# Subject matrices gathered for each tile, 32x32 matmuls, and no arithmetic on GpSimd

## What was changed

- The eight products and the selectors go. GpSimd gathers, for each tile, the raw W0 (transposed) and W1 of its four samples into WSEL (128 partitions x 64) by an indirect DMA. VectorE adds the identity to W1 (`second_layers`), and TensorE computes W0(I + W1) + (I + W1) for each sample with matmuls of 32x32 into the diagonal blocks of a PSUM area that was set to zero once. ScalarE copies the block diagonal matrix to SBUF.
- The rotation tables and all weight rests are computed by VectorE. V1M is made by ScalarE, in four copies with a scale for each partition, in one buffer in place of two.
- The MLP's weights are laid out by slice f of 128 hidden columns (gate, up, their low-rank part, down), loaded, split and waited for slice by slice. Their loads start once BROW has been loaded. The slices' rests 3 to 7 are computed inside the first MLP tiles.
- The mixed tiles rotate through three PSUM banks, and QR has four buffers. The block table is turned by TensorE before it goes to DRAM, so BROW is read in another order. More of the probability copies in the first four attention tiles are ScalarE's.

```diff
+FCOLS = 9 * P
+def piece(f):
+    return slice(0 if f == 0 else W_F + FCOLS * f, WCOLS if f == NF - 1 else W_F + FCOLS * (f + 1))
...
-                if i == 1:
+                if i == 3:
                     sp.dma_start(LATER[:].rearrange("p a i w -> p (a i w)"), later).then_inc(s_later, 16)
-            for i in range(NPIECE):
-                cols = slice(PIECE * i, PIECE * i + PIECE)
+            sp.wait_ge(s_kvm, 1)
+            sp.dma_start(valid, KVM[:]).then_inc(s_kvd, 16)
+            sp.wait_ge(s_brow, 16)
+            for i in range(NF):
+                cols = piece(i)
                 sp.dma_start(WRAW[:, cols], wmlp[:, cols]).then_inc(s_raw[i], 16)
...
@@ gpsimd
-            def select(i):
-                g.tensor_tensor(SEL[i % 2][:], LM[:, :, cols].unsqueeze(3).broadcast_to([P, 2, NQ, T]),
-                                cc(C_I32, T).unsqueeze(1).unsqueeze(2).broadcast_to([P, 2, NQ, T]), ALU.mult).then_inc(s_selg, 1)
...
+            def subject(n):
+                g.indirect_dma_start(WSEL[:, n, :], None, layers, bass.IndirectOffsetOnAxis(SIDX[:, n:n + 1], 0)).then_inc(s_wsel[n // 2], 16)
...
-            def rest_piece(i):
-                pool.wait_ge(s_wh, i + 1)
-                g.tensor_tensor(WR[:, cols], WRAW[:, cols], WH[:, cols].bitcast(F32), ALU.subtract).then_inc(s_wrp, 1)
-            def part_v(k):
-                pool.wait_ge(s_new[k % SQ], 16 * (QB + 1) * (k // SQ + 1))
-                wait(pool, s_av, k - 1)
-                g.tensor_tensor(V1M[k % 2][:], KV1[k % SQ][:, P:KV].unsqueeze(1).broadcast_to([P, QB, P]),
-                                cc(C_BLK, QB).unsqueeze(2).broadcast_to([P, QB, P]), ALU.mult).then_inc(s_vm, 1)
...
+            pool.wait_ge(s_sidx, 1)
+            subject(0)
+            subject(1)
+            window_blocks()
+            for n in range(2, NQ):
+                subject(n)
             pool.wait_ge(s_oidx, 1)
+            for k in range(SQ):
+                old(k)
...
@@ scalar
+            def matrices(p):
+                act.wait_ge(s_mp, p + 1)
+                wait(act, s_x2p, 2 * p - 4)
+                a.activation(BD[p % 3][:].rearrange("p t c -> p (t c)"), PS[:, MATS[p % 2], 0:2 * P], ACT.Copy).then_inc(s_bd, 1)
...
+            def last_values(k):
+                wait(act, s_av, k)
+                for b in range(QB):
+                    m = a.activation(V1M[:, b, :], KV1[k % SQ][:, P:KV], ACT.Copy, scale=cc(C_BLK + b))
+                m.then_inc(s_vm, 1)
...
                     high_h(M, 1)
+                    last_values(t)
                     probs_t(t)
...
@@ vector
-            def blocks(p):
-                dve.wait_ge(s_selp, p + 1)
-                wait(dve, s_x2p, 2 * p - 4)
-                v.tensor_tensor(BD[p % 3][:], PS[:, 4 + p % 2, 0:2 * T].rearrange("p (t c) -> p t c", t=2).unsqueeze(2).broadcast_to([P, 2, QB, T]),
-                                cc(C_BLK, QB).unsqueeze(1).unsqueeze(3).broadcast_to([P, 2, QB, T]), ALU.mult).then_inc(s_bd, 1)
+            def second_layers(p):
+                dve.wait_ge(s_wsel[p], 32)
+                w1 = WSEL[:, 2 * p:2 * p + 2, T:2 * T]
+                v.tensor_tensor(w1, w1, cc(C_I32, T).unsqueeze(1).broadcast_to([P, 2, T]), ALU.add).then_inc(s_w1i, 1)
...
-            for p in range(3, NPAIR):
+            for p in range(5, NPAIR):
                 q_sum(p)
-                if p > 3:
-                    rest_piece(p)
             q_inverse(SQ, NQ, 2)
+            rest_piece(0)
+            rest_piece(1)
...
             rest_x(SQ - 1, SQ - 1, 1, 2)
+            rest_piece(2)
...
                     rest_h(M, 0)
+                    rest_piece(3)
...
@@ tensor
-            def select(p):
-                for n in range(2):
-                    for hh in range(2):
-                        k = 2 * p + n
-                        m = mm(PS[:, 4 + p % 2, T * n:T * n + T], SEL[p // 2 % 2][:, hh, QB * (k % SQ):QB * (k % SQ) + QB, :].rearrange("p b c -> p (b c)"), MALL[:, hh, :],
-                               start=hh == 0, stop=hh == 1)
+            def matrices(p):
+                pe.wait_ge(s_w1i, p + 1)
+                wait(pe, s_bd, p - 1)
+                for n in (2 * p, 2 * p + 1):
+                    for first in (True, False):
+                        for b in range(QB):
+                            rows = slice(T * b, T * b + T)
+                            left = WSEL[rows, n, 0:T] if first else C[rows, C_I32:C_I32 + T]
+                            m = mm(PS[rows, MATS[p % 2], P * (n % 2) + T * b:P * (n % 2) + T * b + T], left, WSEL[rows, n, T:2 * T], start=first, stop=not first)
+                m.then_inc(s_mp, 1)
...
             for p in range(NPAIR):
-                if p + 2 < NPAIR:
-                    select(p + 2)
                 mix(2 * p)
                 mix(2 * p + 1)
+                if p + 2 < NPAIR:
+                    matrices(p + 2)
...
             def gate_base(M, f):
                 wait(pe, s_ga, NF * M + f)
+                if M == 0:
+                    pe.wait_ge(s_wr, f + 1)
...
-            pe.wait_ge(s_wrd, NPIECE // 2)
-            pe.wait_ge(s_wrp, NPIECE // 2)
```

More of the change, by code:

```diff
@@ L60 @@
 C_SGN = C_INV + HALF
-C_ONE = C_SGN + HD
-C_S32 = C_ONE + P
+C_S32 = C_SGN + HD
 C_N16 = C_S32 + 2
@@ L132, in two_pi_parts, with build @@
     return float(c1), float(c2), float(c3)
-def build(nc, x, small, ints, wqkv, wo, wmlp, kvpool, windows, consts, later, window, pick, out, knew, valid, blocks_of):
+def build(nc, x, small, ints, wqkv, wo, wmlp, kvpool, windows, consts, later, window, pick, layers, out, knew, valid, blocks_of):
     ctx = ExitStack()
@@ L180, in build @@
         X = sb("X", [P, NQ, D])
-        SEL = [sb(f"SEL_{i}", [P, 2, NQ, T]) for i in range(2)]
+        WSEL = sb("WSEL", [P, NQ, 2 * T])
         TCK = sb("TCK", [P, NQ, 2, HALF])
         TSK = sb("TSK", [P, NQ, 2, HALF])
-        first_end = at[0] = max(at[0], shared + 28 * 1024 + 1024)
+        first_end = at[0] = max(at[0], shared + 27 * 1024)
         WQKV = sb("WQKV", [P, 2, 4 * P])
@@ L201, in build @@
         OH = sb("OH", [2 * T, NQ], F32R)
-        BD = [sb(f"BD_{i}", [P, 2, QB, T]) for i in range(3)]
+        BD = [sb(f"BD_{i}", [P, 2, P]) for i in range(3)]
         SQK = [sb(f"SQK_{i}", [P, 2 * G, HD]) for i in range(2)]
@@ L243, in build @@
         OWL = sb("OWL", [B, TWN * BLOCK], place=late - 4128)
-        NONE_ = sb("NONE", [P, B + NQ], place=sqq_at)
+        NONE_ = sb("NONE", [P, B + NQ])
         at[0] = shared
-        QR = [sb(f"QR_{i}", [P, H, HD]) for i in range(2)]
+        QR = [sb(f"QR_{i}", [P, H, HD]) for i in range(SQ)]
         QA = sb("QA", [P, H, HD])
@@ L260, in build @@
         OT = sb("OT", [P, 2, QB, T])
-        V1M = [sb(f"V1M_{i}", [P, QB, P]) for i in range(2)]
+        V1M = sb("V1M", [P, QB, P])
         first_end = max(first_end, at[0])
@@ L286, in build @@
         s_xl = [sem(f"s_xl{i}") for i in range(SQ)]
-        s_raw = [sem(f"s_raw{i}") for i in range(NPIECE)]
+        s_raw = [sem(f"s_raw{i}") for i in range(NF)]
         s_row = [sem("s_row0"), sem("s_row1")]
@@ L290, in build @@
             "s_set", "s_idx", "s_widx", "s_tw", "s_arg", "s_trg", "s_tck", "s_tcq"))
[L291 to L294, removed]
+        s_w1, s_cjp, s_sidx, s_cj, s_zero, s_w1i, s_mp, s_vm = (sem(n) for n in (
+            "s_w1", "s_cjp", "s_sidx", "s_cj", "s_zero", "s_w1i", "s_mp", "s_vm"))
+        s_bd, s_x2p, s_xt, s_kvp, s_vc, s_sqk, s_ssk, s_rtk, s_rot, s_rs, s_kn = (sem(n) for n in (
+            "s_bd", "s_x2p", "s_xt", "s_kvp", "s_vc", "s_sqk", "s_ssk", "s_rtk", "s_rot", "s_rs", "s_kn"))
+        s_twp, s_twt = sem("s_twp"), sem("s_twt")
+        s_wsel = [sem(f"s_wsel{i}") for i in range(NPAIR)]
         s_kst = [sem(f"s_kst{i}") for i in range(3)]
@@ L299, in build @@
             "s_qp", "s_qc", "s_sqq", "s_ssq", "s_rtq", "s_riq", "s_qr"))
[L300 removed]
+        s_wh, s_wr = sem("s_wh"), sem("s_wr")
         s_old = [sem(f"s_old{i}") for i in range(SQ)]
         s_new = [sem(f"s_new{i}") for i in range(SQ)]
[L303 to L305 removed]
+        s_kt, s_kts, s_sc, s_sc3, s_mx, s_ex, s_ri, s_pr, s_ptp, s_pta, s_ptb, s_ptd = (sem(n) for n in (
+            "s_kt", "s_kts", "s_sc", "s_sc3", "s_mx", "s_ex", "s_ri", "s_pr", "s_ptp", "s_pta", "s_ptb", "s_ptd"))
+        s_av, s_ot, s_wo, s_x3 = (sem(n) for n in ("s_av", "s_ot", "s_wo", "s_x3"))
         s_xh, s_xr = sem("s_xh"), sem("s_xr")
@@ L332, in unit @@
             return (ring_at(k) + gp, KEYS * b) if b < 3 else (ring_at(k) + 2, KEYS * gp)
+        MIX = (0, 1, 4)
+        MATS = (5, 6)
         block = ctx.enter_context(nc.Block())
@@ L451, in _ @@
                 pool.wait_ge(s_kst[i], 16 * len(range(i, NPAIR, 3)))
-            new(0)
-            for k in range(1, SQ):
+            for k in range(NQ):
+                if k >= SQ:
+                    old(k)
                 new(k)
[L455 to L460, removed]
         @block.scalar
@@ L505, in _ @@
                     kv_pair(p - 1)
```

(122 more changed lines are left out.)

165 lines of the change are left out of this document (69 added, 96 removed).

## The computation

```python
w = L0_weights[subjects]                       # (64, 32, 32)
x = x + einsum('bct,bcd->bdt', x, w) + bias[subjects][:, :, None]
x = x + einsum('bct,bcd->bdt', x, L1_weights[subjects])
# L2: attention over a paged cache: q, k, v, rms norm and rotation of q and k,
#     k and v written to (block, offset), gathered back by block table,
#     a window of 128 keys, softmax, output projection
x = x + attention(x)
# L3: MLP with a low-rank adapter for each group of rows
gate = x @ Wg + (x @ Ag[i]) @ Bg[i];  up = x @ Wu + (x @ Au[i]) @ Bu[i]
h = silu(gate) * up
x = x + h @ Wd + (h @ Ad[i]) @ Bd[i]
```

## Where the time went without the edit

| What | Value |
|---|---|
| Median of 3 runs | 466.54 us (465.56 to 472.11) |
| The profiled execution | 469.13 us, span 467.3 us |
| TensorE busy | 407.8 us (87% of the span) |
| VectorE busy | 265.2 us (57%) |
| ScalarE busy | 175.9 us (38%) |
| GpSimd busy | 188.5 us (40%) |
| GpSimd: V1M, 16 products | 17.4 us |
| Mean granted TensorE clock | 0.94 |
| Chain of waits, by engine | PE 69%, DVE 22%, issue 4%, ACT 3% |

### Profiler output for the unedited kernel

The page is one execution under the profiler, slowest core; times in us unless marked ns, Lnnn a source line. Parts: engine busy times, 40 slices in busy tenths (PEclk is TensorE's granted clock), DMA queues, the critical chain, the costliest instruction groups (busy, mean ns, idle before and its releaser), DMA issues.

```text
span 467.3 us, 8264 instructions
## 1 busy us (share of the span) xinstructions
PE 407.8 (87%) x3258; PEld 322.4 (69%) x3258; DVE 265.2 (57%) x521; ACT 175.9 (38%) x503; POOL 188.5 (40%) x176
## 2 busy tenths in 40 slices
PE   2799958846768899999899999989999996999994
PEld 2687746735656677777687777768877775778872
DVE  5839984869863564564663555567456434333332
ACT  2134334754421544434552434436244443221221
POOL 3288820886677753735446264635500000000000
PEclk9998768977976999999999999999999999799999
DMA  8396212111122112112031101203000000000001
GB/s 290 86 369 230 58 64 71 24 26 35 51 67 65 46 37 58 46 27 66 13 105 29 37 21 50 66 7 108 10 11 2 1 2 0 20 26 1 0 0 45
DMA packets 16129, 26.55 MB, mean 57 GB/s; under 512 B 5012, under 2 KB 11372, under 8 KB 16092
## 3 DMA queue, kind: packets, MB, share of 16 engines
q0 software_dynamic: 6944, 12.44, 9.6%
q1 hardware_dynamic: 8780, 12.86, 7.9%
q10 hardware_dynamic: 368, 0.73, 0.5%
HBM read 28.26 MB, written 4.22 MB: 69 GB/s over the span
## 4 chain that ended last, share of the span: by engine, by line
PE 69%; DVE 22%; issue 4%; ACT 3%; DMA 1%; DVEq 0%
PE PS L1312 15%; PE PS L1314 14%; PE PS L1313 14%; PE PS L1134 7%; PE PS L1305 3%; PE PS L1258 3%; DVE PEXP L960 3%; PE PS L1181 2%; PE PS L1296 2%; DVE KVN L816 2%; PE PS L1298 2%; PE PS L1249 1%; PE PS L1168 1%; PE PS L1193 1%; DVE PR L961 1%
## 5 line engine op out<-in xcount | busy, mean ns | idle before, releaser
L419 POOL DMA_INDIRECT KV<-k_new,NIDX x64 | 67.6, 1056 | 43.4 <-DMA k_new<-KVN 20.1
L411 POOL DMA_INDIRECT KV<-in_kvpool,OIDX x64 | 63.2, 987 | 22.2 <-issue 18.7
L1312 PE MATMUL PS<-XH,WH 128*128 128x512 f32 x144 | 61.3, 426 | 2.2 <-DVE XR L980 1.5
L999 DVE SCALAR_TENSOR_TENSOR GA<-TH,PS 128x512 f32<-128x512 f32 x32 | 22.0, 688 | 68.3 <-ACT TH L582 68.3
L1313 PE MATMUL PS<-XR,WH 128*128 128x512 f32 x144 | 58.4, 406 | 0.0
L1314 PE MATMUL PS<-XH,WR 128*128 128x512 f32 x144 | 58.3, 405 | 0.0
L552 ACT ACTIVATE PEXP<-PS,NMX 128x160 f32<-128x160 f32 x128 | 48.6, 400 | 24.8 <-DVE NMX L949 24.8
L432 POOL TENSOR_TENSOR V1M<-KV,C 128x512 f32<-128x512 f32 x16 | 17.4, 1089 | 81.6 <-PE PS L1298 81.5
L1312 PE MATMUL PS<-HH,WH 128*128 128x512 f32 x96 | 39.6, 412 | 3.7 <-DVE HR L1012 3.6
L582 ACT ACTIVATE TH<-PS 128x512 f32<-128x512 f32 x32 | 19.2, 599 | 62.6 <-PE PS L1314 62.6
L588 ACT ACTIVATE HH<-HF 128x512 fp32r<-128x512 f32 x32 | 20.3, 633 | 57.9 <-DVE HF L1006 57.9
(11 more groups left out here) (193 smaller groups left out, 823.2 us busy)
## 6 DMA issues: line engine op xcount, KB each, us to landing
WRAW<-in_wmlp SPq DMA_DIRECT2D x8, 624.0 KB, 10.8
X<-in_x SPq DMA_DIRECT2D x4, 512.0 KB, 7.1
k_new<-KVN SPq DMA_DIRECT2D x8, 256.0 KB, 2.1
out<-QT SPq DMA_DIRECT2D x8, 256.0 KB, 2.4
KV<-k_new,NIDX POOLq DMA_INDIRECT x80, 2.6
KV<-in_kvpool,OIDX POOLq DMA_INDIRECT x64, 2.8
WQKV<-in_wqkv SPq DMA_DIRECT2D x1, 512.0 KB, 5.6
BROW<-blocks_of ACTq DMA_DIRECT2D x1, 448.0 KB, 6.0
```

The costliest lines, as they stand in the source:

```text
L411: g.indirect_dma_start(KV0[k % SQ][:, j, :], None, kvpool, bass.IndirectOffsetOnAxis(OIDX[:, QB * k + j:QB * k + j + 1], 0)).then_inc(s_ol ...
L419: g.indirect_dma_start(KV0[k % SQ][:, j, :], None, knew, bass.IndirectOffsetOnAxis(NIDX[:, QB * k + j:QB * k + j + 1], 0), bounds_check=NT ...
L999: v.scalar_tensor_tensor(GA[:], TH[:], 1.0, PS[:, 0, :], ALU.add, ALU.mult).then_inc(s_ga, 1)
L1312: mm(o, wh, high, start=start, stop=False)
```

## On the chip

The kernel now needs 2.9% less time.

The changed kernel takes 453.83 us (452.94 to 454.49, 4 runs) against 466.17 us of the kernel before: 12.3 us less. The ratio is 0.971, 95% interval 0.964 to 0.978, so it is faster. The time lies inside the forecast range of 438 to 459 us, above the forecast value of 448.5 us.

The account below looks back on a forecast made before the run. From 142 us on TensorE was taken as nearly full (304.6 of 325.3 us busy), so gains lay mostly in its idle time and matmuls before. Terms of -7, -5, -3, -3, +1, -1 summed to minus 18: 448.5 us, range 438 to 459.

Parts of the forecast that it names:

- Stalls of VectorE: Mostly before 142 us: GpSimd's arithmetic stalls VectorE by some 15 us, about half where TensorE then waits: minus 7 us.
- the half that was taken to be hidden: Of some 15 us of VectorE stall, only about half was taken to fall where TensorE then waits.
- Selection matmuls: On TensorE, 128 small matmuls needing about 6 us replace 11.8 us, with fewer ahead of the keys: minus 5 us.
- The wait for the gathered matrices: At the start: an added wait for the gathered matrices, taken as hidden behind input loads, with no cost in the sum.
- Two weight rests fewer ahead of attention: Of four weight rests (5.8 us) that VectorE works off ahead of attention, half go behind it: minus 3 us.
- First four attention tiles: There GpSimd's products (17.4 us for sixteen) and two query rotations leave VectorE: minus 3 us.
- Later: plus 1, minus 1: Later, remaining rests fall in VectorE's idle time and ScalarE's scaled copies precede its wait: plus 1; slightly higher clock: minus 1.

## Afterwards

### Why the prediction came out as it did

The forecast was 18 us less by a sum of terms, and the measured gain is 12.3 us. The direction and the main mechanism were right, several sizes were not, one term gave nothing, and one wait was not seen.

The main cause of the measured outcome is that GpSimd no longer subtracts weight rests while VectorE works on the keys and on the owners of rows (which new row, if any, stands at each place of the window). With the four subtractions alone put back on GpSimd the changed kernel took 464.64 us in place of 453.83; with them alone taken off GpSimd the kernel before went from 468.64 to 463.9 us, although VectorE then did them in the open for 5.5 us. Either way they are worth some 8 to 11 us: the second run gives 10.2 by its medians and 8.2 by its profile, the first 10.8 across two series of runs and 8.4 by the gain that is left in its own.

- *Stalls of VectorE: 15 us in all, minus 7 us.* Right in kind, and too small in what it was worth. The total was about right. In the kernel before two instructions beside the weight subtractions lasted 8.64 and 2.83 us in place of 0.42 and 0.32, and beside the products of the rotation tables one lasted 2.62 in place of 0.43 and two together 2.49 in place of 0.48: 14.9 us too long, and there are some smaller ones.

```profile
16.93 2.49 DVE L758 TENSOR_SCALAR TLO<-C,REM 128x16 f32<-128x16 f32 x2
...
36.51 2.62 DVE L808 TENSOR_TENSOR RS<-RA,RB 128x256 f32<-128x256 f32 x1
...
58.92 2.83 DVE L853 TENSOR_TENSOR ODIF<-OWN 64x163 f32<-64x163 f32 x1
```

What failed is the half that was taken to be hidden. With the subtractions taken off GpSimd in the kernel before, which frees it of 10.7 us of these, the queries started 8.6 us earlier. With them put back in the changed kernel, VectorE's instructions were stretched by 9.2 us in all, the queries started 8.0 us later and attention 11.1 us later. Little was hidden, since VectorE's work on the owners and the rotated keys is what TensorE, ScalarE and the stores wait for there. The Trainium skill, in "SBUF — State Buffer", section "Who interferes with whom", says that VectorE reads a second SBUF input through a port shared with GpSimd, and that one of the two then blocks for the whole instruction. The traces agree: a 128x256 product of two SBUF tiles lasted 3.71 us beside a subtraction of GpSimd, and one with an input in PSUM kept its 0.41 us.
- *Selection matmuls: 11.8 us replaced by about 6, minus 5.* They cost TensorE 4.4 us and not 6, so that more was saved than forecast; what it is worth was not shown by itself. A step that saves TensorE time counts only where TensorE is not about to wait. Doubling the new matmuls moved the start of the queries by 0.4 us, because TensorE then waited that much less for the first store (below), and by 3.0 us once that wait was gone. In that proportion the 7.4 us saved would be worth 5 us at the queries without the wait (an estimate).
- *The wait for the gathered matrices, at nothing.* Nearly right in its effect, and not in its place: it is not hidden. The first gather takes 5.86 us to land and stands in the chain of waits of the changed kernel; with it the first tile's mixing starts at 17.0 us in place of 15.5. What follows makes it good, and the first keys and values start at 24.9 us in place of 27.2.
- *Not in the sum: the first store behind the weights.* The forecast had no term for what the loads' later start does to what is issued behind them. The burst of eight slices left the queue's issue side at 34.3 us, the first store of new rows at 36.2, and it landed at 52.0 us. ScalarE waited 10.2 us for its buffer, TensorE 4.8 us for ScalarE, and TensorE then ran the next pair at nearly half its rate. With the slices' loads spread behind the stores the kernel took 449.33 us, with the loads issued earlier 448.98 us, and 453.83 us as it is. This wait costs some 5 us (4.5 and 4.9 between these medians, 5 and 6 by the ratios to the kernel before), most of the distance between 448.5 and 453.8. The Trainium skill, in "DMA: Bandwidth & Descriptors", section "Queues, rings and completion order", says that each DMA engine consumes the descriptors of one queue's ring in order; a store of 2.1 us that takes 15.8 behind the loads fits that, though no run put the store into another queue.
- *Two weight rests fewer ahead of attention, minus 3.* This failed. From the first matmul of the queries to the first scores it is 21.4 us before and 21.5 after. The rests left VectorE's part of the path there, where three of 1.36 us had stood in the chain of waits, but two more query rotations, of about 1.8 us each, moved into it, and of four weight conversions of ScalarE (1.2 to 1.4 us each) three stand between its query copies and one behind them, where before there were two and both behind them. The forecast counted the rotations as a gain in the next stage and not as a cost in this.
- *First four attention tiles, minus 3.* From the first scores to the first MLP slice it is 44.6 us before and 41.6 after, as forecast in size. Part of it is no gain, as the two query rotations that left this stage were paid for in the one ahead. What GpSimd's products and the probability copies given to ScalarE are worth was not measured apart.
- *Later: plus 1, minus 1.* From the first MLP slice to the last super tile it is 255.5 us before and 254.5 after. ScalarE's scaled copies (20.4 us in all) and the rests on VectorE (1.35 us each) are indeed hidden. The last 1.7 us of the profiled difference stand in the last super tile (69.0 us before, 67.3 after). They are most likely a difference between two executions: in the kernel before TensorE there had a granted clock of 0.89 from 388 to 420 us, in the changed one 1.00 from 376 to 408 us, in the corresponding stretch. With only the four subtractions moved, the kernel before has the same code there and took 67.5 us, at a granted clock of 1.00 from 386 to 418 us.

Up to the start of the queries the terms of 7 and 5 us forecast 12 us, and 9.1 came. Three profiles divide it. Taking the subtractions off GpSimd brought the start from 76.80 to 68.23 us (8.6). All else that the change does in that stage, the selection among it, would have brought it to 61.29, where it stands with the loads spread (6.9 more). The wait for the store put it back to 67.66 (6.4 lost).

In short, the stalls were worth more than forecast, the 3 us for the weight rests gave nothing, and a wait of some 5 us was missed. The errors partly cancelled. That the time lies 5 us from the forecast and inside the range is in part luck.

### What to carry to other kernels

Where GpSimd computes on SBUF beside VectorE, look in the timeline for VectorE instructions that last far longer than their like and end with GpSimd's. Such stretches count almost in full when VectorE is on the path (here 8.6 of 10.7 us), and moving the work to VectorE can pay even if it has to be done in the open, as it did here. When a load is delayed or made larger, list what is issued behind it in the same queue and who waits for that; a small store that frees a buffer is the dangerous one. And a term that takes work out of one stage must name the stage into which it goes.

### What the runs showed of the hardware that had not been expected

- GpSimd's hold on VectorE ends with GpSimd's instruction to within 0.3 us and spared a reduction with one SBUF input (128x256, 0.41 us) and a product with an input in PSUM (0.41 us). An operation on a scalar and two SBUF tensors of 64x167 was held as well, for 2.70 us in place of 0.38. Nor is one tensor input enough to be spared: in the kernel before, two instructions with one tensor of 128x16 and two scalars for each partition took 2.49 us beside two products of GpSimd (1.27 us each), and in the changed kernel 0.48 us.
- A store that takes 2.1 us by itself took 15.8 us behind a burst of weights. Where the burst came earlier the slowest took 6.3 us, and 6.0 us where the slices were loaded one at a time between the stores.
- A wait of 4.8 us of TensorE was followed by matmuls at nearly half the rate: from 49.0 to 54.3 us the granted clock was 0.52, near the lower of its two levels (1.2 of 2.4 GHz), and the next eight matmuls of keys and values took 3.62 us in place of 1.99.
